# Attention and 4-bit FFN layer on 8 cores: FFN weights cast to bytes by GpSimd's transfers, K and V stores on ScalarE's queue, a new slot table for VectorE

**Profile.** The page is one execution under the profiler, slowest core; times in us unless marked ns, Lnnn a source line. Parts: engine busy times, 40 slices in busy tenths (PEclk is TensorE's granted clock), DMA queues, the critical chain, the costliest instruction groups (busy, mean ns, idle before and its releaser), DMA issues.

```text
span 2051.8 us, 38861 instructions; the slowest of 8 cores (2021.9 to 2051.8 us)
## 1 busy us (share of the span) xinstructions
PE 1899.0 (93%) x13696; PEld 884.3 (43%) x13696; DVE 985.9 (48%) x1366; ACT 454.9 (22%) x499; POOL 618.3 (30%) x585
## 2 busy tenths in 40 slices
PE   1999979797996999999999999999999999999997
PEld 1566434343443444444444444444444443444443
DVE  4677332232433003221566567667666665666552
ACT  2456100000100100000333333333333332333320
POOL 2111100000000000000444454544554564565654
PEclk8999989999998999999999999999999999999999
DMA  6665866638899034411344445445555545455554
GB/s 172 219 227 193 187 203 175 167 138 203 259 254 286 21 100 159 142 62 49 113 126 140 134 140 166 145 142 166 157 154 166 156 143 173 140 158 172 160 149 153
DMA packets 192236, 326.65 MB, mean 159 GB/s; under 512 B 75954, under 2 KB 103986, under 8 KB 180658
## 3 DMA queue, kind: packets, MB, share of 16 engines
q1 hardware_dynamic: 146400, 280.84, 43.4%
q0 software_dynamic: 5264, 29.64, 7.1%
q10 hardware_dynamic: 40386, 13.69, 2.8%
HBM read 253.33 MB, written 87.82 MB: 166 GB/s over the span
## 4 chain that ended last, share of the span: by engine, by line
PE 81%; DMA 10%; DVE 5%; issue 2%; ACT 1%; POOL 1%; SPq 0%; POOLq 0%; DVEq 0%; ACTq 0%
PE pd L678 34%; PE ps L620 20%; PE ps L642 9%; PE ps L600 5%; PE ps L703 4%; PE pa L750 3%; DMA vd<-stg 2%; PE ps L730 2%; DMA kd<-stg 2%; PE ps L587 1%; DVE mx L939 1%; DMA wraw<-wq 1%; DMA xt<-xin 1%; DVE ffw L847 1%; DMA out<-fy 1%
## 5 line engine op out<-in xcount | busy, mean ns | idle before, releaser
L678 PE MATMUL pd<-ffw,xnT 128*128 128x512 fp8e4 x3584 | 843.5, 382 | 0.4 <-DVE tt L964 0.4
L678 PEld LDWEIGHTS pd<-ffw,xnT 128*128 128x128 bf16 x3584 | 319.2, 98 | 360.9 <-issue 10.4
L620 PE MATMUL ps<-ring,xnT 128*128 128x512 bf16 x2048 | 448.8, 382 | 26.5 <-DVE stg L804 25.5
L1050 ACT ACTIVATE et<-ps 128x1024 bf16<-128x1024 f32 x256 | 261.9, 1023 | 683.4 <-PE ps L730 683.4
L939 DVE TENSOR_REDUCE mx<-ps 128x8 bf16<-128x1024 f32 x256 | 313.1, 1223 | 202.6 <-PE ps L703 201.0
L620 PEld LDWEIGHTS ps<-ring,xnT 128*128 128x128 bf16 x2048 | 201.5, 99 | 273.4 <-issue 36.1
L642 PE MATMUL ps<-xnT,ring 128*128 128x512 bf16 x1024 | 229.6, 388 | 33.2 <-ACT stg L1037 22.1
L804 DVE TENSOR_TENSOR stg<-ps,bias 128x512 bf16<-128x512 f32 x64 | 44.1, 691 | 377.3 <-PE ps L620 330.8
L1173 POOL TENSOR_TENSOR qbd<-qst,mask 128x512 bf16<-128x512 bf16 x128 | 134.0, 1047 | 278.0 <-PE ps L730 277.0
L1181 POOL TENSOR_TENSOR xr<-xr,tt 128x512 f32<-128x512 f32 x112 | 146.3, 1307 | 97.5 <-DVE tt L964 97.5
L1173 POOL TENSOR_TENSOR kbd<-kst,mask 128x512 bf16<-128x512 bf16 x128 | 140.2, 1095 | 112.4 <-PE ps L703 105.5
(11 more groups left out here) (67 smaller groups left out, 1242.0 us busy)
## 6 DMA issues: line engine op xcount, KB each, us to landing
wraw<-wq SPq DMA_DIRECT2D x64, 1024.0 KB, 7.2
xt<-xin SPq DMA_DIRECT2D x64, 512.0 KB, 7.9
raw<-qt SPq DMA_DIRECT2D x56, 512.0 KB, 4.7
xr<-xin SPq DMA_DIRECT2D x112, 256.0 KB, 3.4
out<-xr SPq DMA_DIRECT2D x112, 256.0 KB, 2.3
fy<-out SPq DMA_DIRECT2D x75, 256.0 KB, 3.3
out<-fy SPq DMA_DIRECT2D x75, 256.0 KB, 3.4
od<-avs ACTq DMA_DIRECT2D x512, 18.0 KB
```

Source lines behind the costliest of these rows:

```text
L620: ins = e.matmul(ps[:, mm * 512:(mm + 1) * 512], xnT[:, k, m * 128:(m + 1) * 128], ring[:, (oo + 4) % 6 * 8 + kk, :], start=(k == 0), stop ...
L678: ins = e.matmul(pd[u % 3][:, :], xnT[:, k, m * 128:(m + 1) * 128], ffw[:, hb % 3, c % 4, q * 512:(q + 1) * 512].bitcast(FP8), start=(c == ...
L1050: e.activation(et[:, hh * 1024:(hh + 1) * 1024], ps[:, hh * 1024:(hh + 1) * 1024], AF.Exp, scale=INVSQ / (XS * XS)).then_inc(s_ex, 1)
```

**Old kernel.**

| what | value |
|---|---|
| time, median of 3 runs | 2052.64 us (2051.35 to 2056.21) |
| the profiled execution: its own time, its span | 2053.38 us, 2051.8 us |
| spans of the 8 cores | 2021.9 to 2051.8 us |
| TensorE busy on the slowest core | 1899.0 us (93%) |
| VectorE, ScalarE, GpSimd busy | 985.9, 454.9, 618.3 us |
| TensorE idle for VectorE's or ScalarE's evictions into `stg`, whole span | 25.5 + 22.1 + 11.0 us |
| TensorE idle for the row maxima, from 970 us on | 31.1 us, 22 times, longest 3.2 us |
| mean share of the DMA engines, 540 to 660 us, and 660 to 710 us | 0.89, 0.21 |

**Computes.**

```python
xn = layernorm(x)                                  # x: (1, 16384, 4096) f32
q = einsum('bse,edh->bsdh', xn, Wq) + bq           # 32 heads of 128
k = einsum('bse,edh->bsdh', xn, Wk) + bk           # 8 heads, repeated 4 times
v = einsum('bse,edh->bsdh', xn, Wv) + bv
scores = einsum('bsdh,bseh->bsde', q, k) / sqrt(128)   # 128 x 128 for each token
attn = softmax(scores)
a = einsum('bsde,bseh->bsdh', attn, v)             # (.., 128, 32)
W = stack([qweight >> 4, qweight & 15]) * scales + zeros   # 4096 x 4096, 4 bits
f = xn @ W.T + 2 * (xn @ lora_A.T) @ lora_B.T
out = x + a.reshape(1, 16384, 4096) + f
```

**Patch.** It has six parts.

1. The int32 FFN weights of blocks 1 to 7 are cast to bytes by the transfer (`raw` is U8), and these loads are issued by GpSimd and not by SyncE. VectorE's splits read contiguous bytes.
2. The stores of K and Q (`kq_store`) move from SyncE's queue to ScalarE's. V is stored in whole rows of 1 KB (`vd` is 4096 x 512), and `v_load` gathers instead.
3. The first octet of each following block is issued only when the octet before it has landed; the first Wq loads wait for octet 3.
4. The biases are summed on one partition at the start, go through DRAM (`bd`), and come back spread over 128 partitions.
5. At the start, the first tiles' work on VectorE comes ahead of the splits, and `rawl` has five buffers at other places.
6. In the third stage `turn_max` stands at slot 6 of 13, not 8; a table gives each period at most one long VectorE step at slot 7. The two halves of a split stand in two periods, except those of the last four of a block, which share one. The attention's output is scaled in quarters and not in halves.

```diff
-AT_MT = 8
-AT_LONG = 10
+AT_MT = 6
+AT_LONG = AT_MT + 1
...
+def scale_slot(u):
+
+    s = unit_end(u) + 1
+    return s if (s - S0) % HP in range(1, AT_MT + 1) else phased(s, 2)
...
-def dequant_slot(n):
-    nb, c = divmod(n, 8)
-    b = 512 * (nb - 2)
-    if c < 4:
-        return phased(b + 60 + 100 * c, AT_LONG)
-    return phased(b + 457, AT_LONG) + HP * (c - 4)
+def long_slot(p):
+    return S0 + HP * p + AT_LONG
...
+def _place(step, first, last):
+    free = [p for p in range(first, last) if p not in STEPS]
+    calm = [p for p in free[:2] if p not in _scaled]
+    p = (calm or free)[0]
+    STEPS[p] = [step]
+    return p
...
+for _nb in range(2, FNB):
+    _b = 512 * (_nb - 2)
+    _p = -(-(_b + 458 - S0 - AT_LONG) // HP)
+    for _c in range(4, 8):
+        STEPS[_p + _c - 4] = [("split", 8 * _nb + _c, h) for h in range(2)]
+for _m in range(MT):
+    _p = 16 * _m + 19
+    for _i in range(5):
+        _p = _place(("recip", _m) if _i == 0 else ("out", _m, _i - 1), _p + 1, _p + 12)
+for _nb in range(2, FNB):
+    _b = 512 * (_nb - 2)
+    for _c in range(4):
+        for _h in range(2):
+            _p = -(-(_b + 60 + 96 * _c + 40 * _h - S0 - AT_LONG) // HP)
+            _place(("split", 8 * _nb + _c, _h), _p, _p + 9)
...
+SPLIT_AT = {v[1]: s for s, l in sorted(STEP_AT.items()) for v in l if v[0] == "split"}
...
-RAW_AT = {dequant_slot(n - 2) + 10: n for n in range(18, 64)}
+RAW_AT = {SPLIT_AT[n - 2] + 10: n for n in range(18, 64)}
...
-    vd = nc.dram_tensor("vd", [2048, 1024], BF16, kind="Internal").ap()
+    vd = nc.dram_tensor("vd", [4096, 512], BF16, kind="Internal").ap()
...
-        raw = sb("raw", [128, 2, 1024], I32, TB + 49152)
+        raw = sb("raw", [128, 2, 1024], U8, TB + 49152)
...
-            def split(n):
+            def split(n, half):
                 nb, c = divmod(n, 8)
                 hb = 2 * nb - 1 + c // 4
+                src = raw[:, n % 2, :]
+                if half == 1:
+                    e.tensor_scalar(ffw[:, hb % 3, c % 4, 1024:2048], src, 15, None,
+                                    ALU.bitwise_and).then_inc(s_dq, 1)
+                    return
                 e.wait_ge(s_raw[n % 2], 16 * (n // 2 - 3))
...
-                src = raw[:, n % 2, :].bitcast(U8)[:, 0:4096:4]
                 e.tensor_scalar(ffw[:, hb % 3, c % 4, 0:1024], src, 4, None,
                                 ALU.logical_shift_right)
-                e.tensor_scalar(ffw[:, hb % 3, c % 4, 1024:2048], src, 15, None,
-                                ALU.bitwise_and).then_inc(s_dq, 1)
...
             tile_stats(0)
-            for n in range(4):
-                split_0(n)
             tile_evict(0)
             tile_stats(1)
-            for n in range(4, 8):
+            for n in range(5):
+                split_0(n)
+            tile_evict(1)
+            for n in range(5, 8):
                 split_0(n)
...
+            for n in range(32):
+                kq_store(n)
             e.wait_ge(s_cst, 64)
             for n in range(32, 64):
...
-                e.dma_start(out=vd[tg * 512:(tg + 1) * 512, h * 128:(h + 1) * 128].rearrange(
-                    "(m p) t -> p m t", p=128),
-                    in_=stg[:, n % 2, :].rearrange("p (m t) -> p m t", m=4)
-                ).then_inc(s_sg[n % 2], 16)
+                e.dma_start(out=vd[(n - 32) * 128:(n - 31) * 128, :],
+                            in_=stg[:, n % 2, :]).then_inc(s_sg[n % 2], 16)
+            for n in range(64, 96):
+                kq_store(n)
...
+            oct_landed(3)
             octet(4)
             for i in range(4):
                 e.wait_ge(s_yl[i], 64)
             octet(5)
             for o in range(6, 24):
                 oct_free(e, o - 6)
+                if o % 4 == 0:
+                    oct_landed(o - 1)
                 octet(o)
...
+            for n in range(8, 18):
+                raw_load(n)
             e.wait_ge(s_dm, 96)
...
+                if s in RAW_AT:
+                    raw_load(RAW_AT[s])
```

More of the change, by code:

```diff
@@ L83, in low_slot @@
         return -1000
-    ready = unit_end(u) + 6
     if u % MT == MT - 2:
+        ready = scale_slot(u) + 5
         return phased(ready, 0) if ready < S0 + HP * (NH - 1) else unit_end(u) + 18
+    ready = scale_slot(u) + 5
     k = -(-(ready - S0) // (2 * HP)) * 2
     return S0 + HP * max(k, 2) if k <= NH else unit_end(u) + 18
-def dequant_slot(n):
-    nb, c = divmod(n, 8)
-    b = 512 * (nb - 2)
-    if c < 4:
-        return phased(b + 60 + 100 * c, AT_LONG)
-    return phased(b + 457, AT_LONG) + HP * (c - 4)
+def long_slot(p):
+    return S0 + HP * p + AT_LONG
+NPER = DENSE // HP + 12
+STEPS = {}
+_scaled = {(scale_slot(u) - S0) // HP for u in range(MT, NU)
+           if (scale_slot(u) - S0) % HP > 2}
+def _place(step, first, last):
[19 more added lines that the diff above has]
+            _place(("split", 8 * _nb + _c, _h), _p, _p + 9)
+STEP_AT = {long_slot(p): v for p, v in STEPS.items()}
+OUT_AT = {v[1:]: s for s, l in STEP_AT.items() for v in l if v[0] == "out"}
+RECIP_OF = {s: v[1] for s, l in STEP_AT.items() for v in l if v[0] == "recip"}
+OUT_OF = {s: m for (m, i), s in OUT_AT.items() if i == 3}
+SPLIT_AT = {v[1]: s for s, l in sorted(STEP_AT.items()) for v in l if v[0] == "split"}
 def og_slot(m):
-    return S0 + HP * (16 * m + 20) + AT_LONG
+    return OUT_AT[m, 3]
 def direct(u):
-    return low_slot(u) + 7 > og_slot(u % MT) + 2 * HP + 35
-DEQ_AT = {dequant_slot(n): n for n in range(16, 64)}
-RAW_AT = {dequant_slot(n - 2) + 10: n for n in range(18, 64)}
+    return low_slot(u) + 7 > og_slot(u % MT) + 35
+RAW_AT = {SPLIT_AT[n - 2] + 10: n for n in range(18, 64)}
+SCALE_AT = {}
+for _u in range(MT, NU):
+    SCALE_AT.setdefault(scale_slot(_u), []).append(_u)
 LOW_AT = {}
@@ L115 @@
     X_AT.setdefault(x_slot(_u), []).append(_u)
-UNIT_AT = {unit_end(u): u for u in range(MT, NU)}
 DIRECT = [u for u in range(NU) if direct(u)]
@@ L122 @@
 for _u in FIXUP:
-    _s = max(og_slot(_u % MT) - 14, low_slot(_u) + 27)
+    _o = OUT_AT[_u % MT, _u // MT // 2]
+    _s = max(_o - 14, low_slot(_u) + 27)
     if _load:
@@ L126 @@
     if len(_load) >= 2:
-        _s = max(_s, _add[-2] + 9)
+        _s = max(_s, _add[-2] + 13)
     _load.append(_s)
-    _a = max(og_slot(_u % MT) + 2 * HP, _s + 16)
+    _a = max(_o, _s + 16)
     if _add:
         _a = max(_a, _add[-1] + 4)
-    _a = phased(_a, HP + 7, 2 * HP)
+    _a = phased(_a, 7)
+    while _a - 7 in LOW_AT:
+        _a += HP
     _add.append(_a)
@@ L177, in build_program @@
         ffw0 = sb("ffw0", [128, 2, 4, 2048], U8, TB)
-        rawl = sb("rawl", [128, 4, 1024], I32, TB + 16384)
+        rawl = [sb(f"rawl{i}", [128, 1024], I32, TB + off) for i, off in
+                enumerate((16384, 20480, 8192, 12288, 28672))]
+        bqs = sb("bqs", [1, 4096], F32, TB)
+        bks = sb("bks", [1, 1024], F32, TB + 16384)
+        bsum = sb("bsum", [1, 2048], BF16, TB + 75776)
         abf = sb("abf", [128, KT, 17], BF16, TB + 16384)
@@ L241, in build_program @@
         s_cst = sem("cst")
-        s_bk = sem("bk")
-        s_bq = sem("bq")
+        s_br = sem("br")
         s_bias = sem("bias")
+        s_bst = sem("bst")
+        s_bl = sem("bl")
         s_x = [[sem(f"x{i}{j}") for j in range(4)] for i in range(2)]
@@ L272, in build_program @@
         s_l1e = sem("l1e")
-        s_rl = [sem(f"rl{i}") for i in range(4)]
+        s_rl = [sem(f"rl{i}") for i in range(8)]
         s_raw = [sem("raw0"), sem("raw1")]
@@ L311, in build_program @@
         nc.all_engine_barrier()
+        RAWL = [0, 1, 2, 3, 4, 1, 4, 1]
         def oct_free(e, o):
@@ L397, in sp_prog @@
             y_store(13)
-            e.wait_ge(s_xn, 2 * MT)
-            e.wait_ge(s_cp, MT)
[L400 to L404, removed]
+            e.wait_ge(s_tp, 4 * MT)
+            e.dma_start(out=bias.rearrange("p a n -> p (a n)"),
+                        in_=bd.to_broadcast([128, 2048])).then_inc(s_bl, 16)
+            y_store(14)
+            y_store(15)
+            e.wait_ge(s_cp, MT)
+            e.wait_ge(s_wl[3], 16)
             wq_load(0)
             wq_load(1)
[L407 to L415, removed]
-                wq_next(i)
[L417 to L423, removed]
+            for i in range(64):
+                wq_next(i)
             e.wait_ge(s_ws, 64)
-            for n in range(8, 10):
-                raw_load(n)
             e.wait_ge(s_wst[0], 16 * 16)
@@ L431, in sp_prog @@
             e.dma_start(out=xr[:, 1, :], in_=xin[0:128, 512:1024]).then_inc(s_xr[1], 16)
[L432 to L436, removed]
             e.wait_ge(s_sg[0], 16 * 48)
@@ L452, in v_load @@
                     e.wait_ge(s_av, 16 * (m - 1))
-                e.dma_start(out=vt[:, m % 2, 0:8, :],
-                            in_=vd[m * 128:(m + 1) * 128, :].rearrange("p (h t) -> p h t", h=8)
-                            ).then_inc(s_v[m % 2], 16)
+                rows = vd.rearrange("(b t c p) n -> b t p c n", b=2, t=4, c=4)
+                for b in range(2):
```

(120 more changed lines are left out.)

38 lines of the change are left out of this document (5 added, 33 removed).

**Outcome.** New time over old: 0.9674, so faster.

The kernel became faster: the ratio of its time to that of the kernel before is 0.9674, 95% interval 0.9651 to 0.9698, which is 1985 us against 2052.1 us (0.9674 x 2052.13, the median of all four runs of the kernel before). The two undisturbed runs took 1985.64 and 1986.62 us; in two others the cores of one die ran at a granted clock of 0.82 to 0.90, and these are left out here. The profiled execution took 1985.64 us, its span is 1983.8 us.

A forecast was written before the change was run, and what follows sets the result against it. TensorE was taken to bound the kernel, so only its gaps could be won: 35 (stores) + 12 (row maxima) + 8 (start) = 55 us, from 2052.6 to 1998 us, with a range from 1955 to 2045 us.

The forecast's parts named there:

- The stores of K stood behind Wq loads of 1 MB in one queue and now have another.: Second stage: K stores leave the queue of the Wq loads; with V's, four gaps of 43 us, 35 us counted as gained.
- Those of V become whole rows.: Second stage: V stores become whole rows; with K's, four gaps of 43 us, 35 us counted as gained.
- No gain counted for the 9.0 us at the first evictions.: Second stage: VectorE holds back first evictions until three Wq loads are summed; these start only after octet 3, so no gain.
- The 5.9 us gap behind it: Second stage: one of four long gaps, 43 us together, that the prediction put down to stores of K or V.
- 35 us for the stores.: Second stage: four gaps waiting for K and V stores, 43 us, less a fifth; 35 us gained.
- The fifth that was taken back for weights coming late: Second stage: faster progress leaves less time for the same weights, so 43 us of store gaps count as 35 us.
- 12 of 31.1 us for the row maxima.: Third stage: TensorE waits 31.1 us for row maxima; split halves in separate periods, at an earlier slot, gain 12 us.
- It took back too much for GpSimd's queue.: Third stage: weights go behind GpSimd's additions with the same lead, which counts against the row-maxima gain; no separate size.
- Late weights, its second reason: Third stage: VectorE comes late to row maxima where it waits for the weights themselves, 10.4 us in all.
- The byte loads on GpSimd's queue as a danger.: Third stage: byte loads land later than VectorE's step expects, the strongest way to a slower time, 2106 us.
- The slow case, in which 24 waits of 4 us were to follow: Third stage: late byte loads, 24 waits costing 96 us, time 2106 us; chance of slower by over 0.3% was 0.11.
- 8 us at the start.: At the start, first tiles and weights keep the same bytes; the better order may save 8 us.

**Why the prediction was right or wrong.**

The direction and nearly the size were right: 1998 us was predicted, 1985 us measured, a gain of 67 us instead of 55. That the sum came so close is partly luck, because errors of opposite sign cancel. As means of the eight cores, the second stage gained 39.1 us where 35 were counted and the third 32.9 us where 12 were; the start lost 2.3 us where a gain of 8 was counted, and the tail, which was not in the sum, lost 9.1 us.

The main cause of the measured gain is twofold. In the second stage, which became 39.1 us shorter, the first octet of each weight block (an octet is one transfer with a quarter of the block) is now held back until the octet before it has landed; without that alone the stage is 29.4 us longer and the kernel takes 2016 to 2018 us. In the third stage, 32.9 us shorter, VectorE's long steps no longer pile up in one period of 13 slots; with the piles put back alone the stage is 26.6 us longer and the kernel takes 2007 to 2012 us. Beside these, the whole rows of the V stores count for up to 15.8 us of the second stage.

- **"The stores of K stood behind Wq loads of 1 MB in one queue and now have another."** This step failed. With the K stores alone put back on the old queue the second stage was 687.6 us, against 688.8 us. The K stores of 17.4 and 17.8 us in the trace before were each issued about 2 us after the first octet of the next block, while the octet before that was still in flight. GpSimd's timeline and the chain of waits of before, at the first of the two:
```profile
355.80 0.53 POOL L1108 DMA_DIRECT2D ring<-wv  x1 [6.38 <-PE ps L620]
```
```profile
357.94 17.40 DMA kd<-stg
```
With the octets free again, two such stores took 16.2 and 16.7 us, though they stood in a queue without Wq loads; with the octets held back, the two stores that the next evictions need landed in 5.5 and 4.1 us. The trace had this to be read: the order of issue on GpSimd's queue stood beside the gap, and the prediction looked only at the queue of the store. The Trainium skill says, in "DMA: Bandwidth & Descriptors", section "Issuing engines are not separate DMA queues", that transfers of all issuing engines run on the same 16 engines and interleave; this case agrees, with 718.2 and 716.4 us of second stage for the two queues with the octets free.
- **"Those of V become whole rows."** Right: with V stored in 256-byte pieces again the second stage was 15.8 us longer and TensorE waited 21.9 us for ScalarE's evictions, against 4.8. The two undone parts, octets and V, sum to 29.4 + 15.8 = 45.2 us, more than the 39.1 us gained; the first evictions, which are 2.9 us later than before, would explain some of that, and whether the two costs overlap was not tried.
- **No gain counted for the 9.0 us at the first evictions.** There was a loss: this gap became 16.6 us. The chain of waits before it now runs through octet 3 (16.8 us) and then a Wq load of 16.9 us, and the prediction had put the later start of these loads at nothing. The 5.9 us gap behind it, which the prediction counted among the stores, fell to 1.2 us.
- **35 us for the stores.** Close, 39.1 us for the whole stage, but by a wrong reason for the K half. The fifth that was taken back for weights coming late did not show: none of TensorE's waits in the second stage is for an octet.
- **12 of 31.1 us for the row maxima.** Mis-sized: the waits fell by 28.3 us. The mechanism, two halves of a split in front of a row maximum, was right; the prediction overlooked the attention's output that stood in the same period and made six of the nine long waits, 15.5 us. It took back too much for GpSimd's queue. Late weights, its second reason, stood behind the other three, 8.2 us; these went too, and not by the byte loads, since with int32 loads on SyncE put back VectorE waited 1.0 us for weights. The piles put back brought the waits to 19.9 us as a mean of the cores, from 2.9 after and 29.0 before, so the placing explains 17 of the 26 us of that fall. The rest, and 6.3 us of the third stage's 32.9, are not assigned to a part; the slot of `turn_max` was not tried by itself.
- **The byte loads on GpSimd's queue as a danger.** They did no harm that TensorE felt: from 1000 to 1900 us landing took 4.6 us in the median against 4.8 us, and VectorE waited 0.7 us for them. They brought nothing either: with int32 loads by SyncE put back, and the new table kept, TensorE waited 2.7 us for row maxima and the kernel took 1977.6 to 1987.1 us. The slow case, in which 24 waits of 4 us were to follow, did not occur.
- **8 us at the start.** Wrong: the first stage ends 2.3 us later. The bytes stayed the same, as the prediction said, but the first weight loads start later. GpSimd's timeline on the slowest cores, before and after:
```profile
15.05 2.29 POOL L1084 DMA_DIRECT2D rawl<-qt  x4 [8.66 <-DMA xt<-xin]
```
```profile
23.72 2.80 POOL L1127 DMA_DIRECT2D rawl<-qt  x5
```
In the changed program these loads stand behind two waits that were not there: for the summed biases to be in DRAM, which is done at 21.9 us in the chain of waits, and for the second tile's input. VectorE's last split at the start then ends at 59.9 us, against 46.9, TensorE waits 3.3 us for splits at the first FFN tile, and the third tile's transposes start at 68.7 us, against 65.6. Which of the two waits could go was not tried.
- **The tail was not in the sum.** It grew from 14.2 to 23.3 us, which gave back 9 us. The last 120 us of the chain of waits on the slowest core run mostly through SyncE's queue (the two kinds of output stores are 62% of it, against 10% before), which alternates between the two:
```profile
1862.89 3.77 DMA out<-xr
1867.16 4.65 DMA out<-fy
...
1872.31 3.67 DMA out<-xr
1876.48 3.57 DMA out<-fy
```
SyncE waits for each before it can go on, and so is behind when TensorE ends. With the weights loaded by SyncE again the tail was 17.4 us; why, and where the other 3 us come from, was not tried.

**What to carry to other kernels.**

When a small store is late, look at what all queues issued just ahead of it, not only at its own: here holding back the first large load of each block, by 7 to 8 us at the two places read, was worth 29 us, and a queue of its own for the store nothing. When an engine with long steps must also answer a short, regular question of the bottleneck engine, give each period one long step at most; the sum of its busy time said nothing about the waits (VectorE 48% busy before, 49% after). When the bottleneck's waits are gone, look at the queue that ends last.

**What the runs showed of the hardware.**

- A store of 128 KB (K) that lands in 1.7 to 1.8 us in the median took 12 to 19 us when it was issued 0.4 to 4 us after an octet with another octet still in flight, from SyncE's as well as from ScalarE's queue (17.4 to 18.6 us before, 12.4 to 16.7 us with the octets free, 13.0 to 19.2 us behind the held octets).
- A split of 128 x 1024 bytes on VectorE takes 0.69 us in the median and often 1.5 to 1.8 us beside a GpSimd addition or multiplication, with contiguous bytes too (longest 1.8 and 2.6 us after the change). In the trace before, the 72 splits that ran beside no such operation took 0.65 to 0.75 us, and the 40 that ran beside one 0.68 to 1.80 us. The Trainium skill states in "GPSIMD Engine Reference", section "Key points", that GpSimd shares its SBUF interfaces with VectorE, with contention for VectorE's instructions in a 2-port mode or with two SBUF inputs. A split has one input, and no run here shows its mode. The stretched splits agree with contention there, but no run here took GpSimd's work away.
- On one core the granted clock stayed at 0.75 to 0.81 from 60 to 230 us, with TensorE busy 52.6 of 60 us at its start; on another core of that run it was 0.90 to 1.00 with the same busy time. What set it off is open.
